# Gated graph layer on one core: x loaded first on both queues, every fourth piece split in all four blocks, message and output in shared buffers

### Which function is being tuned?

```python
def layer(x, adj, W_msg, b_msg, W_ih, W_hh, b_ih, b_hh):
    msg = relu((adj @ x) @ W_msg.T + b_msg)
    i_r, i_z, i_n = split(msg @ W_ih.T + b_ih, 3)
    h_r, h_z, h_n = split(x @ W_hh.T + b_hh, 3)
    r, z = sigmoid(i_r + h_r), sigmoid(i_z + h_z)
    n = tanh(i_n + r * h_n)
    return layernorm(x + (1 - z) * n + z * x)      # eps 1e-5, over D
```

### What does the change do?

- The x loads come first, two bands of 32 partitions from each queue; the weight loads move to the SyncE queue behind half of x. Chunk 0 is loaded in two halves with a semaphore each. Chunk 1 still waits until x is split.
- DVE makes `x_high` and `x_whole`; `x_low` is made by GpSimd in quarters 0 and 2, by DVE in 1 and 3. The weight preparation on DVE moves behind the third transpose.
- In every fourth piece all four blocks are split: no whole float32 product, twelve fp32r products. GpSimd subtracts 3, 2, 3, 2 blocks in four pieces as before; DVE 0, 1, 0, 2 (before 0, 1, 0, 1). The second of the two is one piece later.
- Ten matmuls whose result is not used run on TensorE after the weight transposes.
- `msg_high`/`msg_low` lie in `state_high`/`state_low`, the output `y` in `mixed`. The rows of a tile are dealt out as `(t p h)` instead of `(t h p)`, in the state load, in the store and in the transposes; variance and mean go from GpSimd to DVE.

The core of the diff:

```diff
-    rows_v = x.rearrange("(t h p) d -> t p h d", h=QUADS, t=TILES)
-    out_v = out.rearrange("(t h p) d -> t p h d", h=QUADS, t=TILES)
+    rows_v = x.rearrange("(t p h) d -> t p h d", h=QUADS, t=TILES)
+    out_v = out.rearrange("(t p h) d -> t p h d", h=QUADS, t=TILES)
+    def low_by_vector(q):
+        return q % 2 == 1
+    def split_blocks(s):
+        return PER if s % PER == PER - 1 else SPLIT
+    def pool_blocks(s):
+        return (SPLIT, SPLIT - 1, SPLIT, 2)[s % PER]
+    def vector_blocks(s):
+        return range(pool_blocks(s), split_blocks(s))
...
-        y = y_flat.rearrange("p (h d) -> p h d", d=D)
+        y = mixed.rearrange("p (h d) -> p h d", d=D)
+        msg_high, msg_low = state_high, state_low
...
@@ SyncE
             load_x(0)
-            load_chunk(0, 0)
-            for q in range(1, QUARTERS):
-                load_x(q)
-            await_split(QUARTERS)
+            load_x(1)
+            sp.dma_start(w_rows[:, 0, :], w_msg).then_inc(w_in, 16)
...
+            load_x(2)
+            load_x(3)
+            load_half(0)
+            load_half(1)
+            await_split()
             load_chunk(0, 1)
@@ VectorE
             def split_x(q):
+                ve.wait_ge(x_in[q], 16 * QUADS)
+                nc.vector.tensor_copy(x_high[:, x_tiles(q), :],
+                                      x_split[:, x_tiles(q), 0:SPLIT * D]).then_inc(x_high_done, 1)
...
             def lows(t, s, first):
+                for back in range(LAG, LAG + 2):
+                    k = s - back
...
+                    for b in vector_blocks(piece):
+                        if b - pool_blocks(piece) == back - LAG:
+                            subtract_low(tile, piece, b, first and k >= 0)
...
                 if s == 9:
                     ve.wait_ge(r_done, u + 1)
+                    if not isinstance(u, int) or u:
+                        ve.wait_ge(stored, 16 * u)
...
+            for q in range(QUARTERS):
+                split_x(q)
             for s in range(PIECES):
                 turn(0, s, True)
                 lows(0, s, True)
-                if s < QUARTERS - 1:
-                    split_x(s + 1)
+                if s == 2:
+                    prepare_weights()
@@ ScalarE
-                nc.scalar.activation(high[:, s % HALVES, :],
-                                     turned[:, s % RING, 0:SPLIT, :].rearrange("p b r -> p (b r)"),
+                n = split_blocks(s)
+                nc.scalar.activation(highs[s % HALVES][:, 0:n * ROWS],
+                                     turned[:, s % RING, 0:n, :].rearrange("p b r -> p (b r)"),
                                      ACT.Copy).then_inc(high_done, 1)
...
-            load_chunk(0, 0)
-            split_x(0)
-
+            for q in range(QUARTERS):
+                load_x(q)
+            load_half(0)
+            load_half(1)
...
+                copy_highs(0, s, True)
...
+                if s == 0:
+                    await_split()
+                    load_chunk(0, 1)
@@ TensorE
-                pe.wait_ge(piece_turned, PIECES * t + s + 1)
-                nc.tensor.matmul(ps[:, :], x_whole[:, s, :], turned[:, s % RING, SPLIT, :],
-                                 start=(s % (PIECES // 2) == 0), stop=False)
+                start = s % (PIECES // 2) == 0
+                if split_blocks(s) == SPLIT:
+                    pe.wait_ge(piece_turned, PIECES * t + s + 1)
+                    nc.tensor.matmul(ps[:, :], x_whole[:, s // PER, s % PER, :], turned[:, s % RING, SPLIT, :],
+                                     start=start, stop=False)
                 pe.wait_ge(high_done, PIECES * t + s + 1)
-                for b in range(SPLIT):
-                    rhs = high[:, s % HALVES, b * ROWS:(b + 1) * ROWS]
+                for b in range(split_blocks(s)):
+                    rhs = highs[s % HALVES][:, b * ROWS:(b + 1) * ROWS]
...
+            for _k in range(WARM_UP):
+                last = nc.tensor.matmul(ps_z[:, :], ident[:, :],
+                                        w_rows[:, 0:PER, :].rearrange("p k d -> p (k d)"), start=True, stop=True)
+            last.then_inc(warmed, 1)
```

More of the change, by code:

```diff
@@ L52, in gated_graph_layer @@
     CHUNK_INC = 16 * QUADS
+    HALF = COLS // 2
+    WARM_UP = 10
     EPS = 1e-5
-    VE_TILE = PIECES // 2
     LAG = 2
@@ L61, in gated_graph_layer, with chunk_count, x_blocks, x_tiles @@
     x_v = x.rearrange("(h b c) d -> h c b d", h=QUADS, c=LANES)
-    rows_v = x.rearrange("(t h p) d -> t p h d", h=QUADS, t=TILES)
-    out_v = out.rearrange("(t h p) d -> t p h d", h=QUADS, t=TILES)
-    def by_vector(s):
-        return s % 2 == 1
+    rows_v = x.rearrange("(t p h) d -> t p h d", h=QUADS, t=TILES)
+    out_v = out.rearrange("(t p h) d -> t p h d", h=QUADS, t=TILES)
+    def chunk_count(t, q):
+        return CHUNK_INC * (CHUNKS // RAW * t + q // RAW + (1 if q % RAW else 0))
+    def x_blocks(q):
+        return slice(q * BLOCKS // QUARTERS, (q + 1) * BLOCKS // QUARTERS)
+    def x_tiles(q):
+        return slice(q * TILES // QUARTERS, (q + 1) * TILES // QUARTERS)
+    def low_by_vector(q):
[6 more added lines that the diff above has]
+        return range(pool_blocks(s), split_blocks(s))
     def ve_lows(s):
-        return sum(by_vector(k) for k in range(s)) if s >= 0 else ve_lows(s + PIECES) - VE_TILE
+        return sum(len(vector_blocks(k)) for k in range(s)) if s >= 0 else ve_lows(s + PIECES) - VE_TILE
+    VE_TILE = sum(len(vector_blocks(k)) for k in range(PIECES))
     ctx = ExitStack()
@@ L84, in gated_graph_layer @@
         turned = sb("turned", [P, RING, PER, ROWS])
-        high = sb("high", [P, HALVES, SPLIT * ROWS], f32r)
-        low = sb("low", [P, HALVES, SPLIT * ROWS], f32r)
+        highs = [sb(f"high{k}", [P, split_blocks(PER - HALVES + k) * ROWS], f32r) for k in range(HALVES)]
+        lows_of = [sb(f"low{k}", [P, split_blocks(PER - HALVES + k) * ROWS], f32r) for k in range(HALVES)]
         x_high = sb("x_high", [P, TILES, SPLIT * D], f32r)
         x_low = sb("x_low", [P, TILES, SPLIT * D], f32r)
-        x_whole = sb("x_whole", [P, TILES, D])
-        work = sb("work", [P, 4, ROWS])
+        x_whole = sb("x_whole", [P, QUARTERS, SPLIT, D])
+        x_high_last = sb("x_high_last", [P, QUARTERS, D], f32r)
+        x_low_last = sb("x_low_last", [P, QUARTERS, D], f32r)
+        work = sb("work", [P, 3, ROWS])
         x_stage = raw[:, RAW // 2:, :, :].rearrange("p s g c -> p (s g c)").rearrange("p (b d) -> p b d", d=D)
         x_split = x_stage.rearrange("p (t b) d -> p t (b d)", b=PER)
-        agg, mixed, half_hn, y_flat = (work[:, k, :] for k in range(4))
+        agg, mixed, half_hn = (work[:, k, :] for k in range(3))
         tanh_z = half_hn
-        y = y_flat.rearrange("p (h d) -> p h d", d=D)
+        y = mixed.rearrange("p (h d) -> p h d", d=D)
         sum_a = sb("sum_a", [P, ROWS])
-        msg_high = sb("msg_high", [P, ROWS], f32r)
-        msg_low = sb("msg_low", [P, ROWS], f32r)
         state_high = sb("state_high", [P, ROWS], f32r)
         state_low = sb("state_low", [P, ROWS], f32r)
+        msg_high, msg_low = state_high, state_low
         rows = sb("rows", [P, QUADS, D])
@@ L138, in gated_graph_layer @@
         w_in = sem("w_in")
+        x_whole_done = sem("x_whole_done")
         x_high_done = sem("x_high_done")
-        x_low_done = sem("x_low_done")
+        x_low_done_ve = sem("x_low_done_ve")
+        x_low_done_pool = sem("x_low_done_pool")
+        half_in = [sem(f"half_in{k}") for k in range(HALVES)]
+        warmed = sem("warmed")
         piece_turned = sem("piece_turned")
@@ L193, in load_x, with load_half, await_split @@
             def load_x(q):
[L194 to L201, removed]
+                for h in SP_BANDS:
+                    sp.dma_start(x_stage[LANES * h:LANES * (h + 1), x_blocks(q), :],
+                                 x_v[h, :, x_blocks(q), :]).then_inc(x_in[q], 16)
+            def load_half(k):
+                cols = slice(k * HALF, (k + 1) * HALF)
+                for h in SP_BANDS:
+                    sp.dma_start(raw[LANES * h:LANES * (h + 1), 0, :, cols],
+                                 adj_v[h, 0, :, :, cols]).then_inc(half_in[k], 16)
+            def await_split():
+                sp.wait_ge(x_whole_done, QUARTERS)
+                sp.wait_ge(x_high_done, 2 * QUARTERS)
+                sp.wait_ge(x_low_done_ve, QUARTERS)
+                sp.wait_ge(x_low_done_pool, QUARTERS)
             def load_chunk(t, q):
@@ L256, in split_x @@
             def split_x(q):
[L258 to L261, removed]
+                ve.wait_ge(x_in[q], 16 * QUADS)
+                nc.vector.tensor_copy(x_high[:, x_tiles(q), :],
+                                      x_split[:, x_tiles(q), 0:SPLIT * D]).then_inc(x_high_done, 1)
+                last = (q + 1) * PER - 1
+                nc.vector.tensor_copy(x_high_last[:, q, :], x_split[:, last, SPLIT * D:]).then_inc(x_high_done, 1)
+                nc.vector.tensor_copy(x_whole[:, q, :, :],
```

(144 more changed lines are left out.)

45 lines of the change are left out of this document (20 added, 25 removed).

### What does the profiler show before the change?

How to read it: one execution, slowest core, us unless ns; L and a number is a source line. 1 busy time by engine, 2 the same in 40 slices (tenths; PEclk the granted TensorE clock), 3 DMA queues, 4 the chain that set the end, 5 groups by cost and what they waited for, 6 DMA issues and landing times.

```text
span 925.7 us, 11834 instructions
## 1 busy us (share of the span) xinstructions
PE 865.9 (94%) x3272; PEld 608.9 (66%) x3272; DVE 753.4 (81%) x668; ACT 563.2 (61%) x589; POOL 777.0 (84%) x326
## 2 busy tenths in 40 slices
PE   0549999999999999999999999999999999999994
PEld 0326666677767777777777777777777767777772
DVE  1546878898978979888997979888998888899782
ACT  1424666666666666666766666667666666666662
POOL 0328889989998998989898998999899888989891
PEclk9859999999999999999999999999999999999997
DMA  9699999999999999999999999999999999999920
GB/s 269 114 284 313 334 304 307 331 342 350 295 318 347 314 342 314 338 303 330 323 350 344 318 302 323 330 317 350 348 306 349 276 348 311 335 323 329 340 76 22
DMA packets 161526, 281.59 MB, mean 304 GB/s; under 512 B 4967, under 2 KB 30446, under 8 KB 161518
## 3 DMA queue, kind: packets, MB, share of 16 engines
q1 hardware_dynamic: 92976, 146.81, 52.2%
q10 hardware_dynamic: 68542, 134.69, 45.1%
HBM read 277.29 MB, written 4.19 MB: 304 GB/s over the span
## 4 chain that ended last, share of the span: by engine, by line
PE 76%; DMA 13%; DVE 4%; ACT 2%; POOL 2%; issue 1%; SPq 1%; ACTq 0%; POOLq 0%; DVEq 0%
DMA raw<-in_adj 11%; PE ps_a L575 10%; PE ps_a L580 9%; PE ps_a L581 9%; PE ps_b L575 9%; PE ps_a L591 9%; PE ps_b L591 7%; PE ps_b L580 7%; PE ps_b L581 7%; DVE turned L277 2%; DMA raw<-in_x 2%; POOL low L528 2%; ACT high L418 1%; PE ps_m L630 1%; DVE x_low L260 1%
## 5 line engine op out<-in xcount | busy, mean ns | idle before, releaser
L528 POOL TENSOR_TENSOR low<-turned,high 128x1536 fp32r<-128x1536 f32 (+1 forms) x256 | 751.9, 2959 | 125.6 <-ACT high L418 69.7
L277 DVE STREAM_TRANSPOSE turned<-raw 128x2048 f32<-128x2048 f32 x256 | 580.0, 2290 | 127.3 <-DMA raw<-in_adj 112.8
L418 ACT ACTIVATE high<-turned 128x1536 fp32r<-128x1536 f32 x256 | 381.5, 1490 | 322.1 <-POOL low L528 153.1
L580 PE MATMUL ps_a<-high,x_low 128*128 128x512 f32 x384 | 203.8, 531 | 1.7 <-ACT high L418 1.6
L580 PE MATMUL ps_b<-high,x_low 128*128 128x512 f32 x384 | 201.5, 525 | 1.0 <-ACT high L418 1.0
L575 PE MATMUL ps_a<-turned,x_whole 128*128 128x512 f32 x256 | 134.8, 608 | 27.5 <-DVE turned L277 27.5
L581 PE MATMUL ps_a<-high,x_high 128*128 128x512 f32 x384 | 153.8, 401 | 0.0
L581 PE MATMUL ps_b<-high,x_high 128*128 128x512 f32 x384 | 151.1, 393 | 0.0
L575 PE MATMUL ps_b<-turned,x_whole 128*128 128x512 f32 x256 | 130.8, 592 | 1.3 <-DVE turned L277 1.3
L591 PE MATMUL ps_a<-low,x_high 128*128 128x512 f32 x384 | 110.2, 395 | 5.5 <-DVE low L284 5.5
L591 PE MATMUL ps_b<-low,x_high 128*128 128x512 f32 x384 | 109.1, 392 | 0.1
(11 more groups left out here) (93 smaller groups left out, 473.5 us busy)
## 6 DMA issues: line engine op xcount, KB each, us to landing
raw<-in_adj SPq DMA_DIRECT2D x128, 1024.0 KB, 12.7
raw<-in_adj ACTq DMA_DIRECT2D x128, 1024.0 KB, 13.6
raw<-in_x SPq DMA_DIRECT2D x16, 256.0 KB, 7.3
rows<-in_x SPq DMA_DIRECT2D x16, 256.0 KB, 11.5
out<-work SPq DMA_DIRECT2D x15, 256.0 KB, 10.5
out<-work SPq DMA_DIRECT2D x4, 64.0 KB, 1.6
turned<-in_L_gnn_W_ih ACTq DMA_DIRECT2D x1, 192.0 KB
turned<-in_L_gnn_W_hh ACTq DMA_DIRECT2D x1, 192.0 KB
```

The lines of the kernel that those rows point to most:

```text
L277: nc.vector.transpose(dst, src).then_inc(piece_turned, 1)
L418: nc.scalar.activation(high[:, s % HALVES, :], turned[:, s % RING, 0:SPLIT, :].rearrange("p b r -> p (b r)"), ACT.Copy).then_inc(high_done, 1)
L528: nc.gpsimd.tensor_tensor(low[:, s % HALVES, 0:n], turned[:, s % RING, :, :].rearrange("p b r -> p (b r)")[:, 0:n], high[:, s % HALVES, 0: ...
L580: nc.tensor.matmul(ps[:, :], x_low[:, s, b * D:(b + 1) * D], rhs, start=False, stop=False)
```

### How fast was the old version?

| | us |
|---|---|
| median of 3 runs | 927.2 (927.05 to 929.86) |
| the profiled execution: its own time | 927.5 |
| its span in the profile | 925.7 |
| TensorE (PE) busy | 865.9 (94%) |
| GpSimd (POOL) busy | 777.0 (84%) |
| VectorE (DVE) busy | 753.4 (81%) |
| ScalarE (ACT) busy | 563.2 (61%) |
| DMA | 281.59 MB, 304 GB/s |

### What was predicted before the run?

From 30 to 88 us the chain of adjacency chunks was taken to bound the kernel, from 196 us TensorE, busy without a gap. 927.2 - 16 (start) - 8 (steady part) = 903 us, between 893 and 915 us.

### Faster or slower?

Run time stayed within half a per cent, up by 0.35%.

The changed kernel takes 928.14 us, the kernel before 924.46 us (medians of 20 runs each). The ratio is 1.0035, with a 95% interval of 1.0021 to 1.0049: slower by about a third of a per cent. The profiled execution after took 929.5 us, its span is 927.6 us.

The account below looks back on a forecast made before the run.

Parts of the forecast that it names:

- message, output buffers and the moved weight preparation: Parts of the change said to lie off the path, so given no time in the sum.
- The start: From 30 to 88 us: chunk 1 queues directly behind chunk 0, landing at about 47 us instead of 62.5; gain 16 us.
- The fourth blocks: Steady part, every fourth piece: three split products (0.69 us) replace one whole (0.86 us); 8 of at most 10.9 us counted.
- The longer rows of the state load and of the store: Steady part: they ease DMA somewhat; no size of their own, named beside the 8 us counted there.
- The rival that the prediction named: DVE becomes pacer, a fourth piece's second subtraction comes late, tiles grow about 1.5 us; 935 us; slower had chance 0.04.

### Why was the prediction wrong?

**The main cause.** The change moves two tiny operations of the layer norm, variance plus epsilon and minus the mean, from GpSimd to DVE. The first of them, four columns from SBUF to SBUF, is held until GpSimd ends the subtraction that it is running: 1.85 us in the median where 0.17 us would do, in 14 of 16 tiles, right before the transpose of the tile's last piece. ScalarE then rounds that piece late, and TensorE waits for it once in nearly every tile, 13.8 us in all from 100 to 900 us. With only these two put back on GpSimd the changed kernel took 912.0 us instead of 928.1, and those waits were gone. With them left on DVE but reading the moments from PSUM it took 909.5 us, and the operation 0.16 us. In the kernel before, the same move alone cost 9.5 us (934.0 against 924.6). The page "SBUF — State Buffer" of the Trainium skill, section "Who interferes with whom", says that DVE and GpSimd share a pair of ports, which one of them has for a whole instruction while the other waits, and that `tensor_scalar` is among the DVE operations that can need the pair. These runs agree, in the durations just given.

**The step that failed.** The prediction priced the subtractions that DVE gains and put "message, output buffers and the moved weight preparation" off the path. The move of variance and mean, in the same diff, it put at nothing, without giving a reason. The runs put it at 16.1 us (928.1 against 912.0 us). Judged by its busy time before (0.2 us on GpSimd) it looks free. What was to be asked is what GpSimd does at that moment: in the kernel before it was busy 92% of the steady stretch with work that reads and writes SBUF (51.60 of 56 us).

The trace of the kernel before already showed such a hold, in its start. There DVE subtracts to get `x_low`, all in SBUF, four times. The first ran with GpSimd idle; two of the others, with the subtraction of GpSimd beside each (start, us, engine, line, operation):

```profile
10.94 1.76 DVE L260 TENSOR_TENSOR x_low<-raw,x_high 128x1536 fp32r<-128x1536 f32 x1 [9.99 <-ACT x_high L391]
...
26.20 3.46 POOL L528 TENSOR_TENSOR low<-turned,high 128x1536 fp32r<-128x1536 f32 x1 [24.71 <-ACT high L418]
28.25 3.03 DVE L260 TENSOR_TENSOR x_low<-raw,x_high 128x1536 fp32r<-128x1536 f32 x1 [3.72 <-ACT x_high L391]
...
42.92 3.46 POOL L528 TENSOR_TENSOR low<-turned,high 128x1536 fp32r<-128x1536 f32 x1 [5.43 <-ACT high L418]
44.25 3.75 DVE L260 TENSOR_TENSOR x_low<-raw,x_high 128x1536 fp32r<-128x1536 f32 x1 [2.93 <-ACT x_high L391]
```

Both end 1.62 us after GpSimd's subtraction (31.28 against 29.66 us, 48.00 against 46.38 us), about the length of the one that ran alone. One operation with three durations, 1.76, 3.03 and 3.75 us, is the sign to look for.

**The start: right, a little too large.** Forecast was 16 us, by issuing the second adjacency chunk (chunk 1) right behind the first. The traces show 13.9 us up to the first tile's message product, and the kernel with the new start, but with the fourth blocks and the two layer-norm operations as before, took 12.05 us less than the kernel before. Chunk 1 was forecast at 47 us. In the chain of the changed kernel it is late by four:

```profile
31.55 0.32 ACTq L467
31.89 19.05 DMA raw<-in_adj
```

It landed at 50.9 us, since ScalarE's half was issued only behind the start of the first rounding, at 31.6 us (SyncE's half at 26.7 us). Chunk 3, forecast near 75 us, landed at 75.7. The start was changed in several ways at once; what the ten extra matmuls or the new split of `x` between DVE and GpSimd give of it was not tried.

**The fourth blocks: right in mechanism, nothing in the total.** In every fourth piece the fourth block was to be split as well. Forecast was 8 us of a possible 10.9: one float32 product of 0.86 us against three fp32r products of 0.69 us. With the held operation out of the way a tile did fall from 52.98 to 52.36 us, 0.62 us of the 0.68 us that four such exchanges give. But the kernels without and with the exchange took 912.5 and 912.0 us. In their traces the time from the first tile's message product to the last tile's differs by only 5.2 us, since the first four of these steps with the fourth blocks split still took 53.5 to 54.1 us; the first message product comes 3.0 us later, and the tail is 1.5 us longer. These last figures are from one profile each. Why the first tiles stay long there was not isolated; the traces show DVE busy 713 of 780 us in place of 676, so it may be that it has less room to catch up. The longer rows of the state load and of the store, which were to ease DMA somewhat, brought nothing in the tiles: 52.98 us with them and neither of the other two parts, 52.92 us before.

**The two together.** The prediction said that DVE would stand at some 95% and that its loop was only a little faster than TensorE. From 110 to 890 us DVE was busy 93% of the time with the held operation and 91% with the two operations on GpSimd; it had little slack, as forecast. The hold adds about 25 us to DVE's work in every kernel that has it. Of these the time shows 6.0 us with the new start and eight subtractions a tile, 9.5 us in the kernel before, which also has eight, and 16.1 us with twelve. With the hold in place, splitting the fourth blocks makes the kernel slower by some 10 us (928.1 against 918.5 us). The rival that the prediction named, DVE as the pacer because the second subtraction of a fourth piece comes late, with 1.5 us more a tile, came close in size (1.2 us in the median tile). That is luck: TensorE waited for DVE's subtractions 2.9 us in all from 100 to 900 us, and the cause was the hold. "Slower" had been given a chance of 0.04.

**The sum.** Forecast: 16 + 8 = 24 us less, from 927.2 to 903 us (20 runs put the kernel before at 924.5). Measured from before to after in the traces: 13.9 us less in the start, 16.3 us more in the tiles, 0.5 us less in the tail. Without the held operation the kernel takes 912.0 us, inside the forecast range of 893 to 915 us; nearly all of that gain comes from the start.

### What carries over to other kernels?

An operation moved between DVE and GpSimd is priced by what the other of the two runs at that moment, not by its own busy time: here four columns took up to 2.4 us, and with their source in PSUM 0.16 us. A duration that varies from one execution of the same operation to the next, in a trace taken before the change, can give such a hold away. When a diff has several parts, price each one that adds an instruction to the engine with the least slack, however short it is, and look at what stands right behind it in that engine's order. On an engine with little slack two small costs together can be much more than their sum (here 16.1 us for one of them beside the other, 6.0 us without): undo them one at a time and together.

### What did the hardware show that was not expected?

- The hold is no matter of size: it struck operations of 2, 3 and 4 columns, and in the start of the kernel before those of 1536. In the changed kernel's start, a DVE `tensor_scalar` of 3 columns took 2.52 us and a DVE `tensor_tensor` of 2 columns, with both sources in SBUF, took 2.03 us, each until GpSimd's subtraction ended; in the kernel before, where GpSimd had no work yet, both took 0.16 us. In the kernel with the moments in PSUM and in that with the two operations back on GpSimd, the one of 3 columns began before the next subtraction and took 0.15 us. No saving shows there (the first message product came at 107.2 and 105.5 us, against 103.4), but that is one profile each, and the cost of these two was not tried alone.
- It is not every DVE operation: a copy of one column, SBUF to SBUF, just ahead of the held one, took at most 0.16 us in every tile of both kernels, though GpSimd's subtraction was running around it in 11 and 13 of the 16; the four operations that make the moments from SBUF to SBUF took at most 0.18 us each, the transposes kept their 2.29 us, and the subtractions with one source in PSUM their 0.65 us.
- A low DMA share and a short wait of DVE for DMA are not signs of the hold. Both go with more time spent on DVE, whatever it is spent on:

```
                                     DMA share,      DVE's wait for     time
                                     110 to 890 us   DMA, 100 to 900
kernel before                             1.02            84.2          924.5
before, the two operations on DVE         0.98            67.8          934.0
new start alone                           1.00            85.3          912.5
new start, the two operations on DVE      0.96            67.0          918.5
new start, fourth blocks split            0.97            54.3          912.0
changed kernel (both, and the hold)       0.96            51.3          928.1
```

The last two have nearly the same shares and waits, and differ by 16 us.
